# Copying the variance sums out of their bank early, and moving a token's last third-layer product

### Which function is being tuned?

```python
h = layer_norm(x @ fc0_w + fc0_b, ln0_g, ln0_b)            # 3 -> 32 channels
h = jnp.transpose(h, (0, 3, 1, 2))
for i in range(LAYERS):                                     # LAYERS = 4
    x1 = spectral_conv(h, w1, w2)                           # 12x12 modes kept in each half
    x2 = jnp.einsum('bchw,oc->bohw', h, conv_w[i]) + conv_b[i][None, :, None, None]
    h = x1 + x2
    h = jnp.transpose(h, (0, 2, 3, 1))
    h = layer_norm(h, ln_g[i], ln_b[i])                     # over the 32 channels
    if i < LAYERS - 1:
        h = gelu(h)
    h = jnp.transpose(h, (0, 3, 1, 2))
h = jnp.transpose(h, (0, 2, 3, 1))
h = gelu(h @ fc1_w + fc1_b)                                 # 32 -> 128
h = gelu(h @ fc2_w + fc2_b)                                 # 128 -> 64
h = h @ fc3_w + fc3_b                                       # 64 -> 1
return h[..., 0]
```

### What does the change do?

In cycles after a head group, VectorE copies the sums from bank 0 to the tile `newt` ahead of `token_start`; `estimate` and the first step of `statistics` then read `newt`, and `pointwise(u, 0)` of the next cycle waits for the copy. `third(u - 2, 3)` goes behind `pointwise(u, 1)`, writes bank 4 and waits for the third `scale`; `token_end` goes behind the four `scale`s. The wait on `token_end` moves from `spread` to `hidden` and `forward_y`.

```diff
+def over_head(u):
+    return u >= 1 and stage(u - 1)[0] == LAYERS
...
         def pointwise(u, w):
             k, b, g = stage(u)
             if w == 0:
-                need(pe, st_done, NST * (u - 1) + 1)
+                if over_head(u - 1):
+                    need(pe, sums_in, heads(u - 1))
+                else:
+                    need(pe, st_done, NST * (u - 1) + 1)
...
         def spread(u, j):
-            if j == 1:
-                need(pe, m3_cp, 2 * heads(u))
...
         def forward_y(u, ip):
             f = forwards(u)
+            need(pe, m3_cp, 2 * heads(u))
...
         def hidden(u, n):
             if n == 0:
                 need(pe, h_done, 2 * u + 1)
                 need(pe, z_done, 4 * u + 4)
+                need(pe, m3_cp, 2 * hi)
...
         def third(u, j):
-                    m = mm(ps[32 * ct:32 * ct + 32, 1 if j < 3 else 6, :], f3[:, j, :], g2[:, ip, x5, :],
+                    m = mm(ps[32 * ct:32 * ct + 32, 1 if j < 3 else 4, :], f3[:, j, :], g2[:, ip, x5, :],
...
                 pointwise(u, 0)
                 if stage(u)[0]:
                     inverse_y(u, 0)
-            if u >= 2 and stage(u - 2)[0] == LAYERS:
-                third(u - 2, 3)
             if last:
                 for j in range(4):
                     spread(u - 1, j)
             if now:
                 pointwise(u, 1)
+            if u >= 2 and stage(u - 2)[0] == LAYERS:
+                need(pe, z_done, 4 * (u - 1) + 3)
+                third(u - 2, 3)
+            if now:
                 if stage(u)[0]:
                     inverse_y(u, 1)
...
+        def take_sums(u):
+            need(dve, var_mm, 2 * u + 2)
+            need(dve, st_done, NST * u)
+            v.tensor_copy(newt[:], ps[:, 0, :]).then_inc(sums_in, 1)
...
-            v.scalar_tensor_tensor(out=newt[:], in0=ps[:, 0, :], scalar=EPS, in1=rstd[:], op0=ALU.add, op1=ALU.mult
+            v.scalar_tensor_tensor(out=newt[:], in0=newt[:] if over_head(u) else ps[:, 0, :], scalar=EPS, in1=rstd[:], op0=ALU.add, op1=ALU.mult
...
-            v.tensor_tensor(tok[:], ps[:, 6, :], tok[:], ALU.add).then_inc(m3_cp, 1)
+            v.tensor_tensor(tok[:], ps[:, 4, :], tok[:], ALU.add).then_inc(m3_cp, 1)
...
-            if u >= 2 and stage(u - 2)[0] == LAYERS:
-                token_end(u - 2)
...
                 for j in range(4):
                     scale(u - 1, j)
+            if u >= 2 and stage(u - 2)[0] == LAYERS:
+                token_end(u - 2)
...
                 turn_z(u + 1, 1)
+            if now and over_head(u):
+                take_sums(u)
             if last and not turning:
                 token_start(u - 1)
...
         def estimate(u):
-            need(act, var_mm, 2 * u + 2)
-            s.activation(rstd[:], ps[:, 0, :], ACT.Abs_reciprocal_sqrt, bias=epst[:, 0:1]).then_inc(rs_done, 1)
+            if over_head(u):
+                need(act, sums_in, heads(u))
+            else:
+                need(act, var_mm, 2 * u + 2)
+            s.activation(rstd[:], newt[:] if over_head(u) else ps[:, 0, :], ACT.Abs_reciprocal_sqrt, bias=epst[:, 0:1]).then_inc(rs_done, 1)
```

More of the change, by code:

```diff
@@ L260, in tokenizer @@
     m1_mm, m1_done, m2_mm, m2_done = sem("m1_mm"), sem("m1_done"), sem("m2_mm"), sem("m2_done")
-    m3_mm, m3_cp, tok_out = sem("m3_mm"), sem("m3_cp"), sem("tok_out")
+    m3_mm, m3_cp, tok_out, sums_in = sem("m3_mm"), sem("m3_cp"), sem("tok_out"), sem("sums_in")
     NST = 5
```

### What does the profiler show before the change?

The page is one execution under the profiler, slowest core; times in us unless marked ns, Lnnn a source line. Parts: engine busy times, 40 slices in busy tenths (PEclk is TensorE's granted clock), DMA queues, the critical chain, the costliest instruction groups (busy, mean ns, idle before and its releaser), DMA issues. The chain is left out here.

```text
span 4958.0 us, 195694 instructions
## 1 busy us (share of the span) xinstructions
PE 4190.1 (85%) x92010; PEld 1942.8 (39%) x92010; DVE 2921.9 (59%) x2761; ACT 3172.5 (64%) x2452; POOL 686.9 (14%) x230
## 2 busy tenths in 40 slices
PE   6778787888888888888888888888888888887798
PEld 2344444322344444222344444222344444322466
DVE  6878877221877776221777777221877777221466
ACT  5455565788656666778666666788656666787344
POOL 1111111000211111000111111000211111000133
PEclk8779887999788888999788888999778888999678
DMA  2434433100233333100233333100233333100321
GB/s 53 138 105 127 125 90 121 57 10 5 75 94 114 105 96 98 53 10 5 74 95 107 112 96 97 53 10 5 74 95 112 108 96 98 39 6 3 107 42 29
DMA packets 372450, 364.30 MB, mean 73 GB/s; under 512 B 240831, under 2 KB 307775, under 8 KB 370239
## 3 DMA queue, kind: packets, MB, share of 16 engines
q1 hardware_dynamic: 371646, 351.78, 25.0%
HBM read 244.73 MB, written 106.95 MB: 71 GB/s over the span
## 5 line engine op out<-in xcount | busy, mean ns | idle before, releaser
L835 POOL TENSOR_TENSOR xsq<-h 128x2048 f32<-128x2048 f32 x160 | 576.3, 3602 | 3920.5 <-ACT h L847 3920.5
L847 ACT ACTIVATE h<-ps,cb 128x2048 f32<-128x2048 f32 x320 | 631.8, 1974 | 492.4 <-PE ps L454 451.2
L694 DVE TENSOR_TENSOR h<-ps,h 128x1024 f32<-128x1024 f32 x640 | 738.5, 1216 | 219.2 <-PE ps L473 219.2
L864 ACT ACTIVATE h<-h,bet,gam 128x2048 f32<-128x2048 f32 x320 | 670.5, 2095 | 219.0 <-DVE h L694 219.0
L454 PEld LDWEIGHTS ps<-idft_y,zturn 28*64 28x64 f32 x32768 | 540.1, 193 | 377.8 <-issue 377.6
L454 PE MATMUL ps<-idft_y,zturn 28*64 28x64 f32 x32768 | 587.4, 296 | 61.9 <-issue 61.8
L893 ACT ACTIVATE xsq<-ps,b 128x1024 f32<-128x1024 f32 x512 | 542.3, 1112 | 28.6 <-PE ps L566 28.4
L578 PE MATMUL ps<-xsq,f 128*64 128x512 f32 x2048 | 497.0, 606 | 66.0 <-ACT hturn L903 55.8
L473 PE MATMUL ps<-rstd,selb 32*128 32x512 bf16 x1280 | 284.7, 474 | 296.1 <-DVE h L694 259.5
L771 DVE TENSOR_SCALAR tok<-ps,b 128x512 f32<-128x512 f32 x32 | 24.0, 751 | 855.0 <-PE ps L590 855.0
L747 DVE STREAM_TRANSPOSE zturn<-ps 128x1024 f32<-128x1024 f32 x256 | 319.9, 1249 | 278.5 <-PE ps L542 278.5
(11 more groups left out here) (151 smaller groups left out, 4617.4 us busy)
## 6 DMA issues: line engine op xcount, KB each, us to landing
mix_w<-scr_w SPq DMA_DIRECT2D x336, 384.0 KB, 4.3
scr_x<-xs SPq DMA_DIRECT2D x128, 288.0 KB, 3.7
xm<-scr_x SPq DMA_DIRECT2D x512, 72.0 KB, 2.2
scr_y<-ym SPq DMA_DIRECT2D x96, 384.0 KB, 5.0
yx<-scr_y SPq DMA_DIRECT2D x512, 72.0 KB
mix_w<-in_l_mix SPq DMA_DIRECT2D x48, 384.0 KB, 4.5
scr_w<-mix_w SPq DMA_DIRECT2D x48, 384.0 KB, 2.7
scr_p<-pos_s SPq DMA_DIRECT2D x8, 1024.0 KB, 3.9
```

The costliest lines, as they stand in the source:

```text
L694: v.tensor_tensor(hv, ps[:, 4 + 2 * (j % 2):6 + 2 * (j % 2), :], hv, ALU.mult).then_inc(z_done, 1)
L835: nc.gpsimd.tensor_tensor(sq, hv, hv, ALU.mult).then_inc(sq_half, 1)
L847: s.activation(h[b][:, g, :, w, :], ps[:, 0:4, :], ACT.Identity, bias=cb[:, k:k + 1]).then_inc(y_cp, 1)
L864: s.activation(hv, hv, ACT.Gelu if 0 < k < LAYERS else ACT.Identity, bias=bet[:, k:k + 1], scale=gam[:, k:k + 1]).then_inc(h_done, 1)
```

### How fast was the old version?

| | before |
|---|---|
| median of three runs | 4989.09 us |
| profiled execution | 4959.87 us |
| its span | 4958.0 us |
| PE busy | 4190.1 us (85%) |
| DVE busy | 2921.9 us (59%) |
| ACT busy | 3172.5 us (64%) |
| POOL busy | 686.9 us (14%) |
| mean granted TensorE clock | 0.853 |

### What happened to the run time?

Change in run time: +0.59%.

The changed kernel took 5017.24 us (median of 10 runs, 4997.84 to 5022.44) where the kernel before took 4988.61 us (median of 10). The ratio is 1.0059 with a 95% interval of 1.0047 to 1.0072: 28.6 us slower.

The account below looks back on a forecast made before the run. Between head groups it took the engines to work in one chain, from first convolution half to perceptron. It summed 4989, plus 17 for the round's end, plus some 10 for the clock, less a little, to 5012 us, range 4988 to 5032.

Parts of the forecast that it names:

- The copy of the sums removes a 0.79 us wait, and the statistics then hold the broadcasts: Between head groups: first convolution half ends near 1097.96 instead of 1098.75 us; broadcasts still need statistics ending at 1098.58.
- The second half starts 1.3 us earlier and the product then stands in front of ScalarE's copy: Between head groups: second convolution half starts near 1101.9 instead of 1103.22 us; `third` then adds about 1.0 us before `inverse_y`.
- The lower clock meets the second half and the product: Between head groups: 1.2 GHz makes the half 2.01 instead of 1.14 us, `third` near 1.9 instead of 1.07; chance 0.6.
- the first missed term: 24 cycles between head groups: ScalarE's copy 0.5 to 0.8 us later at lower clock, 12 to 19 us lost, some 10 summed.
- the second missed term: Round's end: transposition 4 us or more later, 12 us in three rounds; `hidden` about 1.5 us later, another 5 us.

### Why was the prediction right?

The forecast was 5012 us in a range of 4988 to 5032, slower by over 0.3% with a chance of 0.60. The measured time was 5017.24 us against 4988.61 us, a ratio of 1.0059 (1.0047 to 1.0072). The direction and the size held, and so did the two mechanisms behind them. Two terms of the sum were off and partly cancelled, and one of them didn't follow from its own parts; that the total came so near is partly luck.

**Main cause.** The move of the last third-layer product and of `token_end` costs more than the early copy of the sums gives. With the move alone the kernel took 1.0053 (1.0031 to 1.0075) of the kernel before, with the early copy alone 0.9993 (0.9971 to 1.0015).

The move costs in two places. The first is each round's end. In the turning cycle behind the last head group (its own group goes on to a next layer), VectorE's transposition, which starts the next stage, has to wait for `token_end`, and that for the product behind a convolution half of 3.69 us: from `token_start` to the transposition 16.84 us instead of 12.16. In the cycle before it, `hidden` waits for `token_end` in the same way, and the cycle takes 49.4 us instead of 45.5. Over three rounds and the last cycle that is 26.8 us. The second place is the 24 cycles between two head groups of a round, where the product and the second convolution half run at the lower clock (1.2 instead of 2.4 GHz) more often: 21 to 26 us against the early copy without the move. There the copy gives 15 to 20 us back, so that 5.3 us are left, and 26.8 + 5.3 is the 32.1 us that the two traces show.

With the product and `token_end` put back to the old place in the seven cycles at the rounds' ends alone, the kernel took 1.0006 (0.9986 to 1.0026) of the kernel before; with them put back in the 24 cycles alone, 1.0006 (0.9991 to 1.0022). Either half of the move is about paid for by the copy; both together are not.

**The copy of the sums removes a 0.79 us wait, and the statistics then hold the broadcasts.** This held. The first convolution half started 3.10 us after `token_start` instead of 3.95. With the move but without the copy, the broadcasts started at +7.09 us, with both at +7.02. So beside the move the copy brought a few us at most (4.3 us over 24 cycles, where two traces of the same sequence differ by up to 4.7). With the copy alone, the product filled the time in which the statistics end, and the 24 cycles took 20.1 us less in one trace and 15.4 us less in another.

**The second half starts 1.3 us earlier and the product then stands in front of ScalarE's copy.** The start held: 10.20 us after `token_start` instead of 11.56. But little of it is the move's: with the early copy alone the second half started at 10.69 us in cycles at full clock, so the move itself gained 0.5 us, for a product of 1.07 us or more that then stands in front of the copy.

**The lower clock meets the second half and the product.** This was the likelier branch, at 0.6, and it came. The half took 1.91 us in the mean of 24 cycles and the product 1.92 us, against 1.65 and 1.15 us before. In a stretch from the second half to the end of `inverse_y` (1103.09 to 1108.72 us) the granted clock was 0.70, where the forecast's cycle before the change had 1.00. That cycle was not typical: the mean over 24 cycles, up to the first `hidden`, was 0.66 before and 0.68 after. So the product moved into a stretch that mostly ran at the lower clock already. The work taken away in front did its part too. With the product at its old place the second half took under 1.3 us in 24 of 72 cycles (three kernels), without it in 3 of 72. With a product of the same shape put back ahead of the broadcasts, its result unused, it did so in 5 of 24, and in these the moved product took 1.08 us. The Trainium skill says in "TensorE: Matmul & The Clock Gate", Part 1, that "the default state is throttled, and activity releases the throttle". The direction of these counts (24 of 72 against 3 of 72) agrees.

**What the clock costs in 24 cycles: the first missed term.** The forecast put 12 to 19 us lost if the clock fell, some 10 us in the sum. The two traces show 5.3 us for all that happens in these cycles, and traces of the same sequence differ by up to 4.7 us. Three things were wrong in it.

- Its 0.5 to 0.8 us a cycle didn't follow from its parts. 0.87 us for the half (2.01 - 1.14) and some 0.8 us for the product, less 0.3 to 0.4 us gained at full clock, are 1.3 us a cycle, or 32 us.
- The gain at full clock was put too low. In a cycle at full clock with the added product, ScalarE's copy came at 14.64 us after `token_start`, 0.8 us ahead of the best cycles before; with the early copy alone and the product at its old place it came at 14.61. The forecast had counted 4.8 us from the start of the second half to the copy with the product in between; at full clock it took 4.2 us. In the cycle that it had read, ScalarE's own `final` (the group's scale and bias) ended at 1107.2 us and held the copy about as long as TensorE did, so that the distance was not TensorE's alone. From 14.64 the lower clock adds 0.87 and 0.88 us, which gives 16.39; the cycles of the changed kernel that ran wholly at the lower clock have 16.38 to 16.65. Against 15.47 that is 0.9 us or more: the forecast's 0.5 to 0.8 came near because two errors cancelled.
- It had taken a full-clock cycle as the kernel before. Before the change 11 of 24 second halves took over 1.9 us, and ScalarE's copy stood 15.99 us after `token_start` in the mean and not 15.47. After it, the mean was 16.17.

**The round's end: the second missed term.** The forecast had 12 us for the transposition and 5 us for the cycle before it. The first measured 14.1 us (3 x 4.7), as the product took 1.94 us there. The second measured 10.4 us (3.95, 3.53 and 2.92). `hidden` was delayed by 2.7 us and not by 1.5, since it waits not only for the product but for `token_end` too (TensorE stood idle 0.91 us for it). The products behind it then ran on at the lower clock: the second `hidden` took 2.09 us and the second `variance` 1.94 us, where they had taken 1.14 and 1.06 us before. From the first convolution half to the end of that `variance` the granted clock was 0.62, before 0.70. The last cycle of the kernel, which the sum left out, took 2.3 us longer; this is less sure, as it took 1.3 us longer in the trace with the copy alone as well.

**Together.** The sum had 17 us for the round's end, where the traces show 26.8, and some 10 us for the 24 cycles, where they show 5.3. The misses point in opposite ways, and the sum came out near the measured time.

### What carries over to other kernels?

- An operation moved to where its engine has slack also moves those who wait for it. Look at every variant of the cycle: at the round's end the waiter was followed in the same queue by the work that starts the next stage, and these seven cycles cost as much (some 25 us) as the 24 common ones.
- Removing a wait is worth what the next wait leaves of it. Here the 0.79 us wait was worth 0.64 to 0.84 us a cycle while other work filled the gap up to the end of the statistics, and 0.2 us or less once that work was moved.
- Before a single cycle of the timeline is taken as the base, read the mean over all of them. In 16 of 24 cycles here the second half ran partly or wholly at the lower clock before the change as well.
- Before a difference between two traces is read as an effect, look at a stretch that the change leaves alone, and at two kernels that share the sequence in question.

### What did the runs show beyond that?

- Filling the gap restored the clock in only 5 of 24 cycles, and with the product at its old place alone (the kernel before) the second half still ran at full clock in 8 of 24. The same instruction sequence met either level. What decides between them was not settled here.
- The stretches and the medians do not agree everywhere. With the copy alone the stretches of the trace are 18.5 us shorter (20.1 us in 24 cycles, less 1.6 us elsewhere), a ratio of 0.9963, where 0.9993 (0.9971 to 1.0015) was measured. The stretches between the rounds, whose code the change leaves alone, differ as much in single traces: from the eighth `token_start` of one round to the first of the next it took 780.4, 779.0 and 779.9 us before, and 777.9, 788.9 and 775.3 us with the copy alone. Without the part up to the transposition, three such stretches took from 13.6 us less (the move alone) to 26.9 us more (the new place at the rounds' ends only) than before. Whether part of a gain is given back there, or is hidden by this spread, stays open.
- In the same way the two halves of the move, each with the early copy, gave 1.0006 and 1.0006, and together 1.0059. The stretches add up to about 6, 9 and 32 us against before. The ratios, with intervals of 0.0013 to 0.0020 to either side, agree with each of these, but they can't divide the cost between the two places to the microsecond.
